# Adding x on TensorE, split own scores for every pair, and an earlier bound of gb in an adaLN block

### What does this kernel compute?

```python
mod = (_silu(L0_c) @ L0_wmod).reshape(L0_c.shape[0], 6, 1, -1)
sa, ca, ga, sb, cb, gb = (mod[:, i] for i in range(6))
ga = (2 * (ga >= 0) - 1) * jnp.maximum(jnp.abs(ga), 0.25)
gb = (2 * (gb >= 0) - 1) * jnp.maximum(jnp.abs(gb), 0.25)
h = _layernorm(x, axis=-1) * (1 + ca) + sa
x = x + ga * attention(h, ...)      # 16 heads, causal, latent keys and values
h = _layernorm(x, axis=-1) * (1 + cb) + sb
x = x + gb * experts(h, ...)        # silu(h wi_0) * (h wi_1) * weight of the top 2 of 8, then wo
```

### Which lines change?

- x is added to the attention's output sum by a matmul with the identity into the same PSUM bank; VectorE reads the statistics and normalises from PSUM; ScalarE copies the sum to `x1` later, for the final addition.
- All `second_columns` follow the output sum, `gb`'s modulation follows the transposes of the second layer norm, and four warm-up products are gone.
- The own scores of pairs 0 and 1 are made of fp32r parts like those of the other pairs. The parts of the keys and of the first queries are made earlier; `qb_lo`, `k_hi` and `k_lo` have buffers of their own.
- `bounded` has four steps for five: half the sign, `g` times it, the maximum with 0.125 times 4, and times the half sign again. gb's first step stands ahead of the exponent of routing.
- GpSimd's lists are reordered: lower parts of queries and gating of `v2` wait for maxima, and the lower part of expert 5 is cut at 512 of 1536 columns and no longer waits for `xn2`.
- The outputs of the gated experts wait for the lower part of their weights only ahead of their second term.

```diff
-        split_at, SPLIT = folded_at + (E - 2) * W3 * 4, NH - 4
-        qb_hi, qb_lo = (nc.alloc_sbuf_tensor_at(n, [P, SPLIT, BLK], F32R, offset=split_at + i * SPLIT * BLK * 4)
-                        for i, n in enumerate(("qb_hi", "qb_lo")))
-        k_hi, k_lo = (nc.alloc_sbuf_tensor_at(n, [P, BANK], F32R, offset=split_at + (2 * SPLIT * BLK + i * BANK) * 4)
-                      for i, n in enumerate(("k_hi", "k_lo")))
+        qb_hi = nc.alloc_sbuf_tensor_at("qb_hi", [P, NH, BLK], F32R, offset=folded_at + (E - 2) * W3 * 4)
+        qb_lo, k_hi, k_lo = sb("qb_lo", [P, NH, BLK], F32R), sb("k_hi", [P, BANK], F32R), sb("k_lo", [P, BANK], F32R)
         lo_first = nc.alloc_sbuf_tensor_at("lo_first", [P, 4, W3], F32R, offset=w_first_at)
...
+            def upper_queries(j):
+                act.wait_ge(*turned(j))
+                act.activation(qb_hi[:, 4 * j:4 * j + 4], q_t[:, 1, 4 * j:4 * j + 4], ACT.Copy).then_inc(qbhi_done, 1)
+
             def take_keys():
...
             take_keys()
+            act.wait_ge(kt_act, 1)
+            act.activation(k_hi[:], k_t[:, 0:BANK], ACT.Copy).then_inc(khi_done, 1)
             absorbed(0)
...
             take_queries(0)
+            upper_queries(0)
             act.wait_ge(ld["mask"], 16)
...
-            def upper_queries(j):
-                act.wait_ge(*turned(j))
-                act.activation(qb_hi[:, 4 * j - 4:4 * j], q_t[:, 1, 4 * j:4 * j + 4], ACT.Copy).then_inc(qbhi_done, 1)
-
             own_part(1)
             take_queries(2)
-            take_scores(0)
-            act.wait_ge(kt_act, 1)
-            act.activation(k_hi[:], k_t[:, 0:BANK], ACT.Copy).then_inc(khi_done, 1)
             for j in range(1, 4):
                 upper_queries(j)
+            take_scores(0)
             take_scores(1)
...
-            act.wait_ge(modb_mm, 2)
+            act.wait_ge(modb_mm, 1)
             second = ps[:, MODB_BANK, :].rearrange("p (n j) -> p n j", j=P)
...
             act.activation(gb[:], ps[:, GB_BANK, 0:HID], ACT.Copy).then_inc(gb_done, 1)
+            act.wait_ge(o_mm, 1)
+            act.activation(x1[:], ps[:, OUT_BANK, 0:HID], ACT.Copy).then_inc(x1_done, 1)
             upper(E - 1)
...
+            x1_ps = ps[:, OUT_BANK, 0:HID]
             dve.wait_ge(o_mm, 1)
-            dve.tensor_tensor(x1[:], ps[:, OUT_BANK, 0:HID], x_tokv[:, SQ], ALU.add).then_inc(x1_done, 1)
-            dve.wait_ge(x1_done, 1)
-            dve.bn_stats(stat2[:], x1[:]).then_inc(st2_done, 1)
+            dve.bn_stats(stat2[:], x1_ps).then_inc(st2_done, 1)
             dve.wait_ge(st2_done, 1)
...
             dve.wait_ge(rstd2_done, 1)
-            dve.tensor_scalar(xn2[:], x1[:], mv2[:, 0:1], rstd2[:, 0:1], ALU.subtract, ALU.mult).then_inc(xn2_done, 1)
+            dve.tensor_scalar(xn2[:], x1_ps, mv2[:, 0:1], rstd2[:, 0:1], ALU.subtract, ALU.mult).then_inc(xn2_done, 1)
             dve.wait_ge(mod_done, 3)
...
-            dve.wait_ge(gb_step, 5)
+            dve.wait_ge(gb_step, 4)
             dve.wait_ge(y_mm, GATED)
...
+            def second_factor():
+                pool.wait_ge(var2_done, 1)
+                pool.tensor_tensor(rstd2[:], var2[:], half_neg[:, 0:1], ALU.pow).then_inc(rstd2_done, 1)
+
+            def lower_queries(j):
+                pool.wait_ge(qbhi_done, j + 1)
+                heads = slice(4 * j, 4 * j + 4)
+                pool.tensor_tensor(qb_lo[:, heads], q_t[:, 1, heads], qb_hi[:, heads].bitcast(F32),
+                                   ALU.subtract).then_inc(qblo_done, 1)
+
+            pool.wait_ge(khi_done, 1)
+            pool.tensor_tensor(k_lo[:], k_t[:, 0:BANK], k_hi[:].bitcast(F32), ALU.subtract).then_inc(klo_done, 1)
+            lower_queries(0)
+
             pool.wait_ge(kv_done, 2)
...
-            def second_factor():
-                pool.wait_ge(var2_done, 1)
-                pool.tensor_tensor(rstd2[:], var2[:], half_neg[:, 0:1], ALU.pow).then_inc(rstd2_done, 1)
-
-            def lower_queries(j):
-                pool.wait_ge(qbhi_done, j)
-                heads = slice(4 * j - 4, 4 * j)
-                pool.tensor_tensor(qb_lo[:, heads], q_t[:, 1, 4 * j:4 * j + 4], qb_hi[:, heads].bitcast(F32),
-                                   ALU.subtract).then_inc(qblo_done, 1)
-
-            pool.wait_ge(khi_done, 1)
-            pool.tensor_tensor(k_lo[:], k_t[:, 0:BANK], k_hi[:].bitcast(F32), ALU.subtract).then_inc(klo_done, 1)
-            lower_queries(1)
+            def half_signs(g, step):
+                pool.tensor_scalar(gsign[:], g[:], 0.0, -0.5, ALU.is_ge, ALU.add).then_inc(step, 1)
...
             def bounded(g, step):
-                pool.tensor_scalar(gsign[:], g[:], 0.0, -2.0, ALU.is_lt, ALU.mult).then_inc(step, 1)
                 pool.wait_ge(step, 1)
-                pool.tensor_scalar(gsign[:], gsign[:], 1.0, None, ALU.add).then_inc(step, 1)
+                pool.tensor_tensor(g[:], g[:], gsign[:], ALU.mult).then_inc(step, 1)
                 pool.wait_ge(step, 2)
+                pool.tensor_scalar(g[:], g[:], 0.125, 4.0, ALU.max, ALU.mult).then_inc(step, 1)
+                pool.wait_ge(step, 3)
                 pool.tensor_tensor(g[:], g[:], gsign[:], ALU.mult).then_inc(step, 1)
-                pool.wait_ge(step, 3)
-                pool.tensor_scalar(g[:], g[:], 0.25, None, ALU.max).then_inc(step, 1)
                 pool.wait_ge(step, 4)
-                pool.tensor_tensor(g[:], g[:], gsign[:], ALU.mult).then_inc(step, 1)
-                pool.wait_ge(step, 5)
...
+            def lower_columns(e, cols):
+                pool.wait_ge(*upper_made(e))
+                return pool.tensor_tensor(w_lo[e][:, cols], w_exp[e].rearrange("p k w m -> p (k w m)")[:, cols],
+                                          w_hi[:, e, cols].bitcast(F32), ALU.subtract)
+
             pool.wait_ge(ga_done, 1)
+            half_signs(ga, ga_step)
             bounded(ga, ga_step)
-            for b in range(3):
+            pool.wait_ge(use_done, 1)
+            for j in range(1, 4):
+                lower_queries(j)
+            pool.wait_ge(use_done, 2)
+            for b in range(4):
                 gate_v2(b)
-            lower_queries(2)
-            gate_v2(3)
-            lower_queries(3)
             for e in range(GATED - 1):
                 lower(e).then_inc(lo_done, 1)
-            lower(GATED - 1, slice(0, 1)).then_inc(lo_half, 1)
+            lower_columns(GATED - 1, slice(0, 2 * M)).then_inc(lo_half, 1)
             second_factor()
-            pool.wait_ge(xn2_done, 1)
-            lower(GATED - 1, slice(1, KH)).then_inc(lo_done, 1)
+            lower_columns(GATED - 1, slice(2 * M, W3)).then_inc(lo_done, 1)
             pool.wait_ge(h2lo_done, 1)
             lower(GATED, slice(0, 1)).then_inc(lo_half, 1)
+            pool.wait_ge(gb_done, 1)
+            half_signs(gb, gb_step)
             pool.wait_ge(route, 7)
...
             lower(GATED + 1).then_inc(lo_done, 1)
-            pool.wait_ge(gb_done, 1)
             bounded(gb, gb_step)
...
                     pe.wait_ge(exp_b, p - 1)
-                if p < 2:
-                    q = q_t[:, 1, 2 * p:2 * p + 2].rearrange("p h q -> p (h q)")
-                    pe.matmul(sbk(p % 2), q, k_t[:, 0:BANK], start=True, stop=True).then_inc(sb_mm, 1)
-                    return
                 pe.wait_ge(klo_done, 1)
-                pe.wait_ge(qblo_done, p // 2)
-                heads = slice(2 * p - 4, 2 * p - 2)
+                pe.wait_ge(qblo_done, p // 2 + 1)
+                heads = slice(2 * p, 2 * p + 2)
                 for i, (q, k) in enumerate(split_terms(qb_hi, qb_lo, (k_hi, k_lo))):
...
             pe.wait_ge(ld["mod_b"], 16)
-            second_columns((0,))
+            pe.matmul(ps[:, OUT_BANK, 0:HID], ident, x_tokv[:, SQ], start=False, stop=False)
             output_of(NP - 2)
             output_of(NP - 1).then_inc(o_mm, 1)
-            second_columns((1, 2, 3))
-            modulation(GB_BANK, wmod_b[:, :, HID:2 * HID]).then_inc(gb_mm, 1)
-            keep_warm(2, REST_BANK)
+            second_columns(range(2 * KH))
             pe.wait_ge(xn2_done, 1)
...
             mm.then_inc(h2_mm, 1)
-            keep_warm(2, REST_BANK)
+            modulation(GB_BANK, wmod_b[:, :, HID:2 * HID]).then_inc(gb_mm, 1)
             def logits():
...
                 pe.wait_ge(h2hi_done, 2)
+                if e == OUT_BANK - 2:
+                    pe.wait_ge(x1_done, 1)
                 if e >= AHEAD:
...
                 if e >= GATED:
-                    pe.wait_ge(lo_done, e - GATED + 1 + E)
+                    pe.wait_ge(gated_done, e - GATED + 1)
                 for i, (x, w) in enumerate(split_terms(act_hi, act_lo, w_parts[e])):
+                    if e >= GATED and i == 1:
+                        pe.wait_ge(lo_done, e - GATED + 1 + E)
                     if x is act_lo:
```

More of the change, by code:

```diff
@@ L216, in build @@
         ABS_BANKS = ((6, 1), (5, 6))
-        WARM_BANK, FRONT_BANK, REST_BANK = 6, 4, 3
+        WARM_BANK = 6
         MODB_BANK = 2
```

### Where does the old version spend its time?

How to read it: one execution, slowest core, us unless ns; L and a number is a source line. 1 busy time by engine, 2 the same in 40 slices (tenths; PEclk the granted TensorE clock), 3 DMA queues, 4 the chain that set the end, 5 groups by cost and what they waited for, 6 DMA issues and landing times.

```text
span 107.8 us, 2460 instructions; the slowest of 8 cores (105.3 to 107.8 us)
## 1 busy us (share of the span) xinstructions
PE 101.6 (94%) x890; PEld 85.3 (79%) x890; DVE 73.2 (68%) x218; ACT 66.1 (61%) x169; POOL 61.1 (57%) x56
## 2 busy tenths in 40 slices
PE   6999999589999999999999999999999999999890
PEld 6988789535977968786978899989879788898690
DVE  0015698779896797699889978787965575630661
ACT  3105386602598469598997979898777731421920
POOL 0000227594920099995392066759698757999940
PEclk9999999999999999999999999999999999999999
DMA  1899999999999999996100000000000000000001
GB/s 32 226 222 320 328 271 285 323 337 338 355 302 334 346 342 343 365 334 267 66 0 6 0 0 6 0 3 0 6 0 0 0 0 3 3 6 0 0 0 49
DMA packets 4316, 15.69 MB, mean 145 GB/s; under 512 B 592, under 2 KB 1360, under 8 KB 4048
## 3 DMA queue, kind: packets, MB, share of 16 engines
q1 hardware_dynamic: 4016, 15.44, 44.0%
q10 hardware_dynamic: 288, 0.10, 0.5%
HBM read 15.40 MB, written 0.13 MB: 144 GB/s over the span
## 4 chain that ended last, share of the span: by engine, by line
PE 75%; DMA 13%; SPq 6%; ACT 1%; issue 1%; DVE 0%; DVEq 0%; ACTq 0%
DMA wqp<-in_wqp 13%; PE ps L1279 11%; PE ps L1103 7%; PE ps L1176 6%; PE ps L1301 6%; PE ps L1170 5%; PE ps L1136 4%; PE ps L1121 4%; PE ps L1059 4%; PE ps L1003 3%; PE ps L1202 3%; PE ps L1146 3%; PE ps L1006 2%; PE ps L1192 2%; PE ps L1288 2%; PE ps L926 2%
## 5 line engine op out<-in xcount | busy, mean ns | idle before, releaser
L885 POOL TENSOR_TENSOR lo_first<-w_first,w_hi 128x1536 fp32r<-128x1536 f32 x4 | 13.8, 3456 | 10.6 <-ACT w_hi L423 10.6
L807 POOL TENSOR_TENSOR rstd<-var_e,half_neg 128x4 f32<-128x4 f32 (+1 forms) x3 | 2.6, 869 | 15.4 <-DVE var_e L545 15.4
L402 ACT ACTIVATE probs<-ps,neg_use 128x128 f32<-128x128 f32 x32 | 9.1, 370 | 1.1 <-DVE neg_use L662 1.0
L781 DVE TENSOR_TENSOR act_lo<-ps,act_hi 128x256 fp32r<-128x256 f32 x8 | 3.4, 424 | 8.1 <-ACT act_hi L498 7.9
L932 PE MATMUL ps<-warm_mat 128*128 128x128 f32 x38 | 7.7, 384 | 1.0 <-DVE k_tok L515 1.0
L932 PEld LDWEIGHTS ps<-warm_mat 128*128 128x128 f32 x38 | 7.4, 296 | 1.1 <-DVE k_tok L515 1.0
L1176 PE MATMUL ps<-k_tok,probs_t 128*64 128x65 f32 x192 | 7.4, 226 | 0.0
L1170 PEld LDWEIGHTS ps<-v_either,probs_t 128*128 128x128 f32 x48 | 6.4, 190 | 1.2 <-issue 0.7
L1176 PEld LDWEIGHTS ps<-k_tok,probs_t 128*64 128x64 f32 x192 | 6.2, 137 | 1.0
L1170 PE MATMUL ps<-v_either,probs_t 128*128 128x130 f32 x48 | 6.8, 277 | 0.1
L498 ACT ACTIVATE act_hi<-ps 128x256 fp32r<-128x256 f32 x8 | 3.0, 380 | 6.2 <-PE ps L1288 6.2
(11 more groups left out here) (222 smaller groups left out, 301.8 us busy)
## 6 DMA issues: line engine op xcount, KB each, us to landing
w_first<-in_w_exp SPq DMA_DIRECT2D x4, 768.0 KB, 21.7
wo<-in_wo SPq DMA_DIRECT2D x2, 1024.0 KB, 19.7
wqn<-in_wqn SPq DMA_DIRECT2D x2, 768.0 KB, 14.8
wqn<-in_w_exp SPq DMA_DIRECT2D x2, 768.0 KB, 24.6
x_tok<-in_xk SPq DMA_DIRECT2D x2, 512.0 KB, 10.1
wmod_b<-in_wmod_b SPq DMA_DIRECT2D x1, 768.0 KB, 22.2
x_t<-in_w_exp SPq DMA_DIRECT2D x1, 768.0 KB, 25.0
x_tok<-in_w_exp SPq DMA_DIRECT2D x1, 768.0 KB, 27.3
```

Source lines behind the costliest of these rows:

```text
L402: act.activation(probs[:, p % 2, u * P:(u + 1) * P], sx(p % 2)[:, u * P:(u + 1) * P], ACT.Exp, bias=bias[:, u:u + 1]).then_inc(exp_x, 1)
L885: return pool.tensor_tensor(w_parts[e][1][:, ks, parts], w_exp[e][:, ks, parts], w_parts[e][0][:, ks, parts].bitcast(F32), ALU.subtract)
```

### How long did it take before?

| what | value |
|---|---|
| median of 3 runs | 110.0 us (109.44 to 110.69) |
| the profiled execution | 109.62 us, span 107.8 us on its slowest core (105.3 to 107.8) |
| busy share of the span | PE 94%, DVE 68%, ACT 61%, POOL 57% |
| granted TensorE clock | full on all cores (0.999 to 1.0) |
| chain that ended last | PE 75%, DMA 13%, SyncE's queue 6%, ACT 1%, DVE 0% |
| TensorE's waits | for a weight load from HBM 1.5 us, for act_hi 0.4 us, for h_hi 0.3 us, for probs_t 0.2 us |
| the five bounding steps of gb on GpSimd | 1.09, 0.86, 0.74, 0.85 and 0.74 us |
| maxima of pair 0 ready | the last step on VectorE, L662, ends at 39.86 us |

### Did it help?

New time over old: 0.9863, so faster.

The change made the kernel faster: 107.97 us (median of 4 runs, 107.75 to 109.16) for 109.72 us (4 runs, 109.30 to 110.69), a ratio of 0.9863 with a 95% interval of 0.9817 to 0.9909. The medians are 1.75 us apart; by the ratio the gain is 1.5 us, 1.0 to 2.0 us. The profiled execution took 107.92 us, and its slowest core has a span of 106.1 us for 107.8 us, at full granted clock as before.

What follows compares the result with a forecast made beforehand. TensorE, 94% busy, was taken to bound the kernel. Terms of 0.34, 0.45, 0.4 and 0.3 us summed to 1.5 us, taken as 1.4 us for moved work: 108.6 us, 8 times in 10 between 107.6 and 109.8 us.

Steps and rivals of the forecast that it cites:

- the other two places: Own scores of pairs 0 and 1, claimed 0.34 us, and the turn from output sum to experts, claimed 0.45 us.
- The end: Last experts: gated weights sooner, saving 0.4 us of TensorE's wait for an activation's upper part and 0.3 us of stretched outputs.
- The gated weights: GpSimd at the end: one bounding step of gb gone, the first ahead of routing, so weights about 1.95 us sooner.
- The output sum: Turn to the experts: VectorE's 0.42 us addition leaves the chain, columns fill the statistics wait, warm-up products go; 0.45 us.
- The identity's matmul: At the output sum: TensorE pays about its cost for x, but it takes the place of modulation columns.
- The own scores of pairs 0 and 1: First two pairs' scores: three fp32r parts hold TensorE 0.69 us against 0.86 us for exact fp32; 0.34 us together.
- The parts: Before the first own scores: key and query parts needed at 32.6 us, estimated ready about 1 us early.
- The feared other side: At routing: GpSimd's half step delays exponent and VectorE's steps, TensorE waits over 1 us before first activation's transpose; about 110.3 us.

### Why was the prediction right, and where its terms were off?

The prediction named 108.6 us, 1.4 us less than before; 107.97 us were measured, 1.75 us less than the 109.72 us beside them. It lay in the range, on the side that was forecast. Of the 0.35 us between forecast and medians little is clear of the runs' noise, as the gain by the ratio is 1.0 to 2.0 us; the stretches of the traces below are finer, the same within 0.1 us on all eight cores.

The main cause is at the end of the kernel, and the experiments settle it. ScalarE copied the upper parts of the last two experts' gb-gated weights ahead of activations that TensorE needed next, and stood 3.4 us waiting because GpSimd bounded gb in five steps behind routing. With four steps, the first ahead of routing, the wait is 1.7 us, and the stretch from the fifth expert's transposes to the end falls from 6.23 to 5.15 us. With the new bound alone in the kernel before, that stretch was 5.15 us and the ratio to before 0.9890; with the old bound put back into the new kernel it was 6.22 us and the ratio rose from 0.9863 to 0.9939. Moving nothing but the two copies one expert later on ScalarE, with GpSimd as slow as it was, gave 5.31 us and 0.9902. So it was the place of the wait in ScalarE's list, and not that the weights themselves were late for TensorE. With the old bound put back the kernel was still 0.7 us faster than before (ratio 0.9939), which fits the 0.66 us that the chains give to the other two places.

Point by point:

- The end was forecast at 0.7 us: 0.4 us for TensorE's wait for an activation's upper part, act_hi, and 0.3 us of the stretched expert outputs behind it. The mechanism was right, its size too small: 1.08 us. Of what the outputs lost to waits inside them the forecast took only 0.3 us. The chain of before has two outputs of 0.97 and 0.91 us against 0.71 us, which is 0.46 us, and transposes of 0.32 us twice against 0.22 us, 0.2 us more, which the forecast left out. Together with the 0.37 us of act_hi and the 0.04 us of issue by it that is all of the 1.08 us. This is the term that was mis-sized most.
- The gated weights were to come 1.95 us sooner; ScalarE's wait for them shrank by 1.75 us, from 3.4 to 1.65 us. GpSimd's step with two operations in one, the maximum and times 4, took 1.08 us where the maximum alone had taken 0.85 us. It made no difference to TensorE, as the weights came early enough even so.
- The output sum was forecast at 0.45 us and gave 0.33 us from VectorE's start behind the sum to the logits. The addition's 0.42 us and 0.04 us of start did leave the chain; 0.13 us went back into the normalisation, 0.54 us for 0.41 us, for which the forecast had no term; the rows speak for its new source, PSUM, as the reason, without a run that shows it. The identity's matmul cost nothing, as forecast: 0.44 us in the place of 0.46 us of modulation columns. gb's modulation, moved between the transposes and the experts, cost nothing either: from the end of the normalisation to the logits both kernels take 2.36 us.
- The own scores of pairs 0 and 1 were forecast at 0.34 us, all of it TensorE's time. The sum of the region came out, 0.33 us, but partly by luck. In three fp32r parts each score is 0.15 us shorter, 0.31 us in all, as the kernel after with the two scores put back to fp32 showed. A new wait gave 0.13 us back ahead of the first score, so that the stretch with the two scores is only 0.18 us shorter, and another 0.15 us lies further on, which stayed won when the two scores were put back to fp32; the traces put it to VectorE's small steps, held up to 1.00 us for 0.17 us beside GpSimd in the old order.
- The parts were ready in time, as forecast: the last of them, the queries' lower part, ended at 31.72 us, 0.7 us ahead of the first score's weight load at 32.46 us. But TensorE did wait there, for VectorE's copy of the unsplit queries, which ended at 32.39 us. Making the keys' lower part early on GpSimd had stretched a VectorE addition ahead of that copy from 0.73 to 1.49 us. The forecast looked at ScalarE and GpSimd there, and not at what their earlier work does to VectorE.
- The feared other side, a late exponent of routing behind the early first step of gb's bound on GpSimd, didn't come: from the logits to the fifth expert's transposes both kernels take 13.6 us.

The forecast was 0.35 us short of the gain between the medians, and the end's term alone was 0.38 us short.

### What carries over to other kernels?

Ask of each wait on an engine that is off the critical path what stands behind it in that engine's list. Where it is something that the bound engine needs, moving the waiting instruction back can be worth about as much as making its producer faster: here 0.9902 for one moved line against 0.9890 for a shorter and earlier chain on GpSimd. When sizing such a wait, add up all pieces of the chain in the disturbed stretch against undisturbed pieces of the same kind, not only the one that the profile calls a wait. And when work of GpSimd is moved earlier, look at what VectorE does beside it in the new place: here that cost 0.13 us in one stretch and won 0.15 us in another.

### What did the hardware show that was not expected?

- A VectorE normalisation of 128x256 fp32 took 0.41 us alone, 0.54 us from PSUM beside a GpSimd subtraction, and 2.42 us from SBUF beside the same subtraction, on all eight cores. A VectorE addition of 128x256 fp32 took 0.41 us alone and 0.73 or 1.49 us beside GpSimd, and a step of 12 elements 1.00 us instead of 0.17 us.
- With x added and normalised on VectorE out of SBUF, TensorE waited 1.84 us. On the slowest core, where it had been busy 0.34 of 2 us, its granted clock then fell to 0.5 for over 4 us, while another core with the same wait kept 1.0. From the logits to the fifth expert's transposes the one took 15.8 us and the other 13.6 us, so that the lower clock cost the slowest core about 2 us on top of the wait.
